# Two halves of the images run one behind the other after attention, with half of a depthwise convolution as diagonal matmuls

### What is the reference?

```python
x = patches @ W.T + b                       # tokens
# layer 0: attention of 16 heads with rope, causal; then
h = bit_linear(x, w1)                       # 8 bits per token row, ternary weights, 256 -> 1024
h = depthwise_conv1d(h, conv_w) + conv_b    # three taps along the 36 tokens of an image
h = silu(h)
x = bit_linear(h, w2)                       # 8 bits: 127 / max|h| of each token, rounded; 1024 -> 256
# layer 1: state space, a circulant transition, diagonal in the frequency domain
h_t = ifft(lambdas * fft(h_{t-1})) + B u_t
y_t = C h_t + D * u_t                       # D * u is the skip product
# then
h = butterfly(x @ W_exp + b_exp); h = gelu(h)
x = butterfly'(h) @ W_con + b_con           # both butterflies are folded into the weights
```

### What was edited?

After attention the tokens run as two halves of 576, cut in the middle of tile 4, so that the work of a tile comes in ten parts. The first half's convolution, quantising, projection, state stage, up and down products are interleaved in every engine's program with the second half's, one stage behind. In eight of the 16 units the whole convolution is three accumulating fp32 products on TensorE with diagonal matrices of the taps, whose result goes through silu straight from PSUM; the other eight have both side taps on VectorE, and GpSimd does none. VectorE does all the scaling and rounding of the hidden activations, reading the scales from PSUM. The skip product is two more products with diagonal matrices that accumulate into the bank of the state product. The down weights are folded between the two halves. Several buffers are laid elsewhere so that the halves don't overwrite each other.

```diff
 
+PARTS = [*((j, 0, P) for j in range(4)), (4, 0, P // 2), (4, P // 2, P), *((j, 0, P) for j in range(5, NT))]
+HALF_PARTS = len(PARTS) // 2
+PARTS_OF_GROUP = [3, 5, 8, 10]
+PART_TILES = [(0, 3), (3, 5), (4, 7), (7, NT)]
+BATCHES = [(0, 2), (2, 4), (4, 5), (5, 6), (6, 8), (8, 10)]
+
+
 UP_PARTS = [(0, NTOK // 2 // P * P), (NTOK // 2 // P * P, NTOK)]
 UP_GROUPS = [(0, 4), (4, 6), (6, NT)]
-UP_TURNS = {0: 4, 6: 2, 7: 1, 8: 2}
-
-DOWN_BLOCKS = {2 * HC - 3.5: (0, 1), 2 * HC - 3: (2,), 2 * HC - 2.5: (3,), 2 * HC - 2: (4, 5), 2 * HC - 1.5: (6, 7)}
-
-
-DVE_TAPS = (2, 4, 6, 15)
-POOL_TILES = [1, 3, 4, 5, 7, 8]
-ACT_TILES = [7, 8]
-SCALE_BATCHES = [(0, NTOK // 2 // P), (NTOK // 2 // P, 6), (6, NT)]
-MIX_AFTER = (3, 5, 7, 9)
-TILES_AFTER = {3: LN_GROUPS[2], 6: LN_GROUPS[3]}
+EARLY = 4
+
+
+UNIT_BLOCK = [0, 1, 2, 3, 4, 5, 7, 6] * 2
+PE_UNITS = (1, 3, 5, 6, 9, 11, 13, 14)
+PE_BLOCKS = (1, 3, 5, 7)
+TILES_AFTER = {4: LN_GROUPS[2], 6: LN_GROUPS[3]}
 
...
             def convolve(n):
-                m = n % HC
+                m = UNIT_BLOCK[n]
                 a = conv_a[n % 3].rearrange("p (i t) -> p i t", t=T)
                 y = conv_y[n % 3].rearrange("p (i t) -> p i t", t=T)
-                if n in DVE_TAPS:
-                    dve.wait_ge(S["f1_y0"], n + 1)
-                    step(stt(y[:, :, 1:T], a[:, :, 0:T - 1], cw[:, m, 0:1], y[:, :, 1:T], ALU.mult, ALU.add))
-                else:
-                    dve.wait_ge(S["f1_y1"], pool_taps_before(n) + 1)
+                dve.wait_ge(S["f1_y0"], mixed_units_before(n) + 1)
+                step(stt(y[:, :, 1:T], a[:, :, 0:T - 1], cw[:, m, 0:1], y[:, :, 1:T], ALU.mult, ALU.add))
                 inc(stt(y[:, :, 0:T - 1], a[:, :, 1:T], cw[:, m, 2:3], y[:, :, 0:T - 1], ALU.mult, ALU.add), "f1_y")
...
-            def quantise_hidden(j):
-                tile = slice(j * P, j * P + P)
-                if j in POOL_TILES:
-                    dve.wait_ge(S["q_mul"], POOL_TILES.index(j) + 1)
-                else:
-                    dve.wait_ge(S["ms_sb"], 1 + [lo <= j < hi for lo, hi in SCALE_BATCHES].index(True))
-                    if j >= 2:
-                        dve.wait_ge(*rounded(S, j - 2))
-                    step(tt(q_tmp[j % 2], h2[:, :, tile], inv_rows[:, tile].unsqueeze(1).broadcast_to([P, HC, P]), ALU.mult))
-                inc(ts(hq[:, :, tile], q_tmp[j % 2], ROUND, ROUND, ALU.add, ALU.subtract), "q2_ok")
-
...
+            def quantise_hidden(p):
+                _, _, cols = place(p)
+                size = cols.stop - cols.start
+                dve.wait_ge(S["ms_ps"], 1 + batch_of(p))
+                if p >= 2:
+                    dve.wait_ge(S["q2_ok"], p - 1)
+                if p == HALF_PARTS:
+                    dve.wait_ge(S["f2_ps"], HALF_PARTS)
+                n = inc(tt(q_tmp[p % 2][:, :, 0:size], h2[:, :, cols],
+                           turn[1][:, scale_columns(p)].unsqueeze(1).broadcast_to([P, HC, size]), ALU.mult), "q_mul")
+                dve.wait_ge(S["q_mul"], n)
+                first = 2 * GT * (p // HALF_PARTS)
+                inc(ts(hq[:, :, cols.start - first:cols.stop - first], q_tmp[p % 2][:, :, 0:size], ROUND, ROUND, ALU.add, ALU.subtract), "q2_ok")
+
...
+
+            convolve(8)
+            largest(0)
             largest(1)
+            token_scales(0)
+            largest(2)
             quantise_hidden(0)
             quantise_hidden(1)
             token_scales(1)
             quantise_hidden(2)
+            token_scales(2)
             add_projection(0)
-            largest(2)
             quantise_hidden(3)
             add_projection(1)
-            token_scales(2)
             quantise_hidden(4)
             add_projection(2)
             add_projection(3)
-            quantise_hidden(5)
             add_projection(4)
-            quantise_hidden(6)
-            add_projection(5)
-            rotate_back(0)
-            add_projection(6)
-            add_projection(7)
-            rotate_forth(0)
-            add_projection(8)
-            rotate_back(1)
-            rotate_forth(1)
-            add_states(0, 4)
-            rotate_back(2)
-            rotate_back(3)
-            rotate_forth(2)
-            rotate_forth(3)
-            add_states(4, NT)
-
 
             dve.wait_ge(S["ld_down"], 16 * LOGB)
             inc(paths(down_u, down_tab, False), "dbf_u")
-            for j in range(NT):
-                dve.wait_ge(S["dn_ps"], j + 1)
-                dve.wait_ge(S["hb_ok"], j + 1)
-                inc(tt(u[:, j, :], rows[j % 2][:, 0:D], h[:, j, :], ALU.add), "dn_o")
+            dequantise(10)
+            dequantise(11)
+            convolve(10)
+            rotate_back(0)
+            dequantise(12)
+            rotate_forth(0)
+            convolve(12)
+            rotate_back(1)
+            add_state(0)
+            add_state(1)
+            rotate_forth(1)
+            dequantise(13)
+            dequantise(14)
+            add_state(2)
+            add_state(3)
+            add_state(4)
+            dequantise(15)
+            convolve(15)
+
+            largest(3)
+            largest(4)
+            token_scales(3)
+            largest(5)
+            token_scales(4)
+            quantise_hidden(5)
+            quantise_hidden(6)
+            quantise_hidden(7)
+            token_scales(5)
+            add_projection(5)
+            quantise_hidden(8)
+            add_projection(6)
+            quantise_hidden(9)
+            add_projection(7)
+            add_projection(8)
+            add_projection(9)
+            add_down(0)
+            rotate_back(2)
+            rotate_forth(2)
+            add_down(1)
+            add_state(5)
+            add_state(6)
+            rotate_back(3)
+            add_down(2)
+            rotate_forth(3)
+            add_state(7)
+            add_state(8)
+            add_state(9)
+            for j in range(3, NT):
+                add_down(j)
...
+            def taps(n):
+                k = PE_BLOCKS.index(UNIT_BLOCK[n])
+                pe.wait_ge(S["f1_a"], n + 1)
+                if n < HC:
+                    pe.wait_ge(S["dg_ok"], k + 1)
+                    if n == PE_UNITS[0]:
+                        pe.wait_ge(S["cm_ok"], 4)
+                    else:
+                        pe.wait_ge(S["f1_h2"], PE_UNITS[pe_units_before(n) - 1] + 1)
+                a = conv_a[n % 3].rearrange("p (q i t) -> p q i t", q=2, t=T)
+                banks = tap_banks(n)
+                y = banks.rearrange("p q (i t) -> p q i t", t=T)
+                for q in range(2):
+                    mm(banks[:, q, :], taps_dg[:, k, 1, :], conv_a[n % 3][:, q * GT:(q + 1) * GT], start=True, stop=False)
+                    mm(y[:, q, :, 1:T], taps_dg[:, k, 0, :], a[:, q, :, 0:T - 1], start=False, stop=False)
+                    ins = mm(y[:, q, :, 0:T - 1], taps_dg[:, k, 2, :], a[:, q, :, 1:T], start=False, stop=True)
+                inc(ins, "dg_y")
+
...
+            def states(p):
+                _, part, cols = place(p)
+                bank = state_bank(p)
+                pe.wait_ge(S["spec_ok"], -(-cols.stop // GT))
+                pe.wait_ge(S["l3_t"], HALF_PARTS * (1 + p // HALF_PARTS))
+                if p == 0:
+                    pe.wait_ge(S["skip_ok"], 1)
+                if p >= 2:
+                    pe.wait_ge(S["cf_h"], p - 1)
+                for c in range(2):
+                    mm(bank[part], spec[c][:, cols], cf[:, c, :], start=c == 0, stop=False)
+                for c in range(DC):
+                    ins = mm(bank[part, c * P:c * P + P], xT[:, c, cols], skip_dg[:, c, :], start=False, stop=c == DC - 1)
+                inc(ins, "cf_ps")
...
                     pe.wait_ge(S["dbf_u"], 1)
                     pe.wait_ge(S["ld_cb"], 16 * HC)
-                    pe.wait_ge(S["cf_h"], NT)
+                    pe.wait_ge(S["fwd_g"], 2)
                 if b >= 2:
                     pe.wait_ge(S["dbf_w"], b - 1)
...
+                pe.wait_ge(S["dbf_w"], HC)
+                pe.wait_ge(S["up_g"], HC if j < EARLY else 2 * HC)
+                if j == 0:
+                    pe.wait_ge(S["f1_a"], 2 * HC)
+                    pe.wait_ge(S["f1_h2"], 14)
+                if j == EARLY:
+                    pe.wait_ge(S["fwd_g"], G)
+                if 2 <= j < EARLY or j >= EARLY + 2:
                     pe.wait_ge(S["dn_o"], j - 1)
                 for m in range(HC):
-                    ins = mm(rows[j % 2][:, 0:D], h2[:, m, j * P:j * P + P], con_w[:, m, :], start=m == 0, stop=m == HC - 1)
+                    ins = mm(down_bank(j), h2[:, m, j * P:j * P + P], con_w[:, m, :], start=m == 0, stop=m == HC - 1)
                 inc(ins, "dn_ps")
+
+            input_turn(0, HALF_TILES[0])
+            expand(0)
+            expand(1)
+            mix_con(0)
+            mix_con(1)
+            expand(2)
+            mix_con(2)
+            mix_con(3)
+            taps(1)
+            for n in range(3, HC + 2):
+                if n in TILES_AFTER:
```

(292 more changed lines are left out.)

419 lines of the change are left out of this document (191 added, 228 removed).

### What does the profiler show before the change?

The page is one execution under the profiler, slowest core; times in us unless marked ns, Lnnn a source line. Parts: engine busy times, 40 slices in busy tenths (PEclk is TensorE's granted clock), DMA queues, the critical chain, the costliest instruction groups (busy, mean ns, idle before and its releaser), DMA issues.

```text
span 327.8 us, 5306 instructions
## 1 busy us (share of the span) xinstructions
PE 245.1 (75%) x2035; PEld 182.6 (56%) x2035; DVE 212.7 (65%) x394; ACT 140.9 (43%) x271; POOL 110.1 (34%) x152
## 2 busy tenths in 40 slices
PE   4999899608778979674441626675567999999996
PEld 3788777406566768552220414454353556778885
DVE  0287669857976938979689889979689760001111
ACT  1022597704555763696785620045305255350000
POOL 1041236270300003331353335387969674000000
PEclk9999999966997999978575555589977899999999
DMA  6986006100460000000000900000400000001001
GB/s 210 417 336 200 0 1 190 52 17 2 78 181 6 5 2 0 2 1 0 0 0 0 127 4 0 0 0 0 127 2 0 0 1 3 0 0 34 32 32 48
DMA packets 10341, 17.30 MB, mean 53 GB/s; under 512 B 1869, under 2 KB 7501, under 8 KB 9805
## 3 DMA queue, kind: packets, MB, share of 16 engines
q1 hardware_dynamic: 10316, 16.97, 17.6%
HBM read 13.69 MB, written 1.18 MB: 45 GB/s over the span
## 4 chain that ended last, share of the span: by engine, by line
PE 43%; DVE 28%; DMA 8%; ACT 7%; issue 7%; POOL 5%; SPq 2%; ACTq 0%; DVEq 0%
PE rows L1114 9%; PE wide L1092 8%; DMA region_e<-in_up 5%; DVE region_r L493 4%; DVE inv_rows L500 3%; PE turn L726 3%; DMA region_x<-in_x 3%; DVE region_r L481 3%; PE rows L1034 3%; PE rows L726 2%; PE rows L815 2%; DVE region_r L567 2%; PE wide L803 1%; DVE region_r L564 1%; DVE stat L298 1%
## 5 line engine op out<-in xcount | busy, mean ns | idle before, releaser
L1124 ACT ACTIVATE u<-h,shift,rstd 128x256 f32<-128x256 f32 x36 | 19.3, 593 | 46.1 <-POOL shift L1400 46.1
L629 DVE TENSOR_TENSOR u<-rows,h 128x256 f32<-128x256 f32 x9 | 3.8, 425 | 53.7 <-PE rows L1114 53.7
L1092 PE MATMUL wide<-xT,w_up 128*128 128x320 f32 (+1 forms) x96 | 35.8, 520 | 0.6 <-ACT xT L1131 0.6
L1114 PE MATMUL rows<-region_e,region_h 128*128 128x256 f32 x144 | 31.2, 379 | 0.0
L1114 PEld LDWEIGHTS rows<-region_e,region_h 128*128 128x128 f32 x144 | 27.4, 190 | 3.8
L1456 POOL TENSOR_TENSOR region_r<-region_r 128x560 f32<-128x560 f32 x12 | 17.0, 1420 | 31.6 <-ACT region_r L1280 31.5
L1394 POOL TENSOR_SCALAR rs<-mv 128x2 f32<-128x2 f32 (+2 forms) x15 | 5.4, 362 | 63.3 <-DVE mv L299 63.0
L1092 PEld LDWEIGHTS wide<-xT,w_up 128*128 128x128 f32 x96 | 18.9, 202 | 12.5 <-issue 7.8
L1356 ACT ACTIVATE region_h<-wide,up_bias 128x512 f32<-128x512 f32 (+1 forms) x16 | 11.8, 739 | 19.6 <-PE wide L1092 19.5
L962 PE MATMUL wide<-xT,w1q 128*128 128x288 bf16 x64 | 14.6, 383 | 7.2 <-DVE region_r L481 6.5
L726 PE MATMUL rows<-region_w,region_x 128*128 128x256 f32 x60 | 16.3, 435 | 4.9 <-DMA region_w<-in_w_tok 4.9
(11 more groups left out here) (194 smaller groups left out, 586.2 us busy)
## 6 DMA issues: line engine op xcount, KB each, us to landing
region_x<-in_x SPq DMA_DIRECT2D x9, 384.0 KB, 11.2
out<-u SPq DMA_DIRECT2D x9, 128.0 KB, 1.7
region_e<-in_w_exp SPq DMA_DIRECT2D x1, 1028.0 KB
w_up<-in_w SPq DMA_DIRECT2D x1, 1024.0 KB, 9.0
region_e<-in_w SPq DMA_DIRECT2D x1, 1024.0 KB, 11.2
region_e<-in_ssm SPq DMA_DIRECT2D x1, 1024.0 KB
region_r<-region_e SPq DMA_DIRECT2D x8, 128.0 KB
region_e<-in_w_con SPq DMA_DIRECT2D x1, 1024.0 KB, 5.0
```

The source lines that it names most:

```text
L1092: ins = mm(bank, w_up[:, k, m * P:m * P + P], xT[:, k, t0 + q * size:t0 + (q + 1) * size], start=k == 0, stop=k == DC - 1)
L1114: ins = mm(rows[j % 2][:, 0:D], h2[:, m, j * P:j * P + P], con_w[:, m, :], start=m == 0, stop=m == HC - 1)
L1124: inc(act.activation(u[:, j, :], h[:, j, :], ACT.Identity, bias=shift[:, j:j + 1], scale=rstd[:, j:j + 1]), "lnq_x" if s == 1 else "ln_x")
```

### How fast was the old version?

| | |
|---|---|
| time, median of 3 runs | 331.39 us (330.79 to 331.56) |
| profiled execution, its own time | 330.07 us |
| span of the profile | 327.8 us |
| mean granted clock of TensorE | 0.87 of full speed |
| busy: PE | 245.1 us, 75% |
| busy: DVE | 212.7 us, 65% |
| busy: ACT | 140.9 us, 43% |
| busy: POOL | 110.1 us, 34% |
| chain that ended last, by engine | PE 43%, DVE 28%, DMA 8%, ACT 7%, issue 7%, POOL 5% |

### Faster or slower?

Slower: a run takes 9.1% more time than it did.

The changed kernel takes 362.51 us (median of four runs, 359.43 to 365.74) against 331.48 us; the ratio is 1.091, 95% interval 1.0835 to 1.0984. It is slower by 31 us. The profiled execution's own time is 363.22 us, its span 361.0 us.

What follows compares the result with a forecast made beforehand. VectorE was taken to set the pace from 118 to 257 us and TensorE from there to the end; 331.4 - 35 (products leaving the end) + 20 (longer stretch ahead) = 316 us, range 303 to 328.

Steps and rivals of the forecast that it cites:

- the strongest counter-case: TensorE's program order: waits of one half's products hold up the other, stalls of 35 us or more, 335 us; slower 0.10.
- The gain at the end: TensorE-bound last stretch: only the second half's up and down products stay, about 36 us instead of 71, 35 us less.
- The cost ahead of it: VectorE-bound stretch after attention, 118 to 257 us before: grows by 20 us through added work, chain latency and joints.
- 3 us of VectorE's work: Stretch ahead of the end: scaling and moved-in down paths and output additions, less convolution savings, net some 3 us more.
- the chain at the end of the second half: Mean and variance to first rotation, 7 us through GpSimd, ScalarE and TensorE, occurring twice there: about 14 us.
- 3 us for all joints between the halves: Handovers between the halves in the stretch ahead of the end: 3 us added.
- nothing for the diagonal products: Convolution on TensorE: 48 matmuls of 288 fp32 columns, 0.39 us each or 19 us, fit into idle time.
- TensorE's idle 56 us: Stretch from 118 to 257 us: TensorE's idle time, claimed to take in the 19 us of diagonal products.
- The scaling multiply on VectorE: Six tiles move from GpSimd to VectorE ahead of the end: 6 x 1.22 us = 7.3 us more.
- savings elsewhere: VectorE's convolution: four of 20 additions fall away, 3.8 us less; some tenths less for each of the rest.

### Why was the prediction wrong?

The forecast was 316 us (303 to 328): 35 us less at the end, 20 us more ahead of it. The kernel takes 362.5 us. The direction was wrong, and the strongest counter-case, 335 us, was still too low.

- **The gain at the end was right.** 35 us less were expected, because the first half's up and down products leave the end; the end went from 71 to 40.3 us, 31 us less.
- **The cost ahead of it was the step that failed.** A growth by 20 us was expected: 3 us of VectorE's work, 14 us for the chain at the end of the second half, 3 us for all joints between the halves, and nothing for the diagonal products. The stretch grew from 139 to 202.7 us, 64 us. VectorE's work in it grew by 6.8 us, its idle time from 20 to 77 us. So the terms that failed are the 3 us for joints and the nothing for the products: the four longest kinds of VectorE's waits, 54 us together, all end at a TensorE product, several of them behind tap products or the other half's up products in program order. Exchanges of order gave back 10 us; the rest of the waiting moved on to the next product. The forecast had such waits only as a counter-case.
- **The chain at the end was nearly right.** The link from a mean and variance through GpSimd, ScalarE, transposes and frequency products takes 7 us, as forecast. In the second half's state stage, where 14 us of waiting had been set, VectorE is idle 18.3 us (283 to 320.7 us). The other 59 us of idle time lie ahead of it: 24.5 us in the first half's convolution, 12.6 us in the second half's, 12.2 us at the second half's maxima and projections, the rest ahead of the convolution (7.0 us) and in the first half's quantising (2.6 us).
- **TensorE's idle time was spent twice.** The forecast put 19 us of diagonal products into TensorE's idle 56 us, and in a separate term took TensorE's busy time at the end from 68 to 36 us, which moves 32 us into the same stretch. Added up that is 83 + 19 + 32 = 134 us for TensorE beside VectorE's 122 us, in a stretch forecast at 159 us. Measured were 150 us for TensorE and 125.5 us for VectorE in 202.7 us. Neither is near full, so it is not the amount of work alone. Even without the diagonal products TensorE was busy 131 us, 16 us more than the 115 us that the other two terms give; the skip product, which the forecast left out, is some 4 us of it.
- **The diagonal products were mis-sized.** The row's mean of 0.43 us is for one of two overlapping rows that each fp32 product has in the trace. A product of 288 columns took 0.47 us from start to start at the full clock, so the 48 are 22.7 us and not 19 us, and six of them stood ahead of an expansion that VectorE waited for. In the kernel before, the changed convolution with its products cost 13.9 us (345.6 against 331.65 us); with it went a block of products that mix the down weights, which stands ahead of the expansions; its share was not measured. In the halves the changed convolution adds 6 to 7 us: 361.8 against 354.9 us with the convolution as before. Leaving 32 of the 48 out gave back about 7 us.
- **The scaling multiply on VectorE was counted at the right work, 7.3 us, but set off against savings elsewhere.** Done alone, without halves, the move of scaling and rounding cost 8.7 us (339.4 against 330.75 us). In the trace 4.5 us of it are VectorE's work and the rest is waiting.

Each half walks through the whole chain. The second half alone, from its first maxima to its last addition of a state product, took 67.3 us with VectorE busy 41.0 us. In the kernel before, a stretch of 74.6 us holds the same stages for all nine tiles (but for the first half's maxima) with VectorE busy 64.7 us. These two stretches read, the changed kernel first:

```profile
248.90:316.20 67.30, 58.98 (x241) 39.27 (x241) 40.99 (x75) 18.40 (x38) 11.43 (x20) 0.90 0.02 6
```

```profile
190.40:265.00 74.60, 50.40 (x197) 31.81 (x198) 64.70 (x107) 21.70 (x39) 49.76 (x56) 0.76 0.05 14
```

The main cause of the loss is the split into halves with what had to move along. With the convolution of the kernel before and no diagonal products it still took 354.9 us, 24.1 us more than before. In its trace the end is 31 us shorter and the stretch ahead of it 55 us longer; of these 55 us VectorE works 13 us and waits 43 us. The changed convolution is the remaining 6 us. Of the 24 us, 8.7 us is what the scaling costs in the kernel without halves. The other 15 us are the split's own part only by subtraction, since no run has the halves without the moved scaling and skip product. In another cut, program order is about a third of the loss: with four exchanges of order and no work added or taken away the changed kernel took 351.7 us, 10 us less. The halves with the convolution as before went from 354.9 to 350.0 us when the second half's maxima no longer stood behind the first half's up products.

Open: the skip product on TensorE was not run by itself. It adds 20 fp32 products of 128 columns of about 0.22 us, 4.4 us of TensorE's work on the way of the state products, and is part of the 15 us. The products that mix the down weights, in one block near the start of the convolution, were not run by themselves either. That the rest is the length of the chain is read from the traces; no run shortened the chain alone.

The Trainium skill, Perfetto Trace Analysis (Optimization Strategy), says that a kernel whose busiest engine changes over time may gain by interleaving those regimes. This trace agrees as far as the end is concerned (71 to 40.3 us) and shows the price: half the tokens took nearly as long through the later VectorE stages (67 us) as all of them had (75 us).

### What carries over to other kernels?

Before two stages are laid over each other, add up every engine's work in the shared stretch once, with all that moves in; if a second engine's sum comes near the first's, the busiest engine's time is no longer an estimate of the length. Splitting a stage in two halves the work of a chain through four engines but not its latency, so price the chain from end to end for each half, at every place where one half hands over to the other, and ask what fills it. In a queue that runs in order, put the small product that another engine waits for ahead of the large ones that nobody waits for yet; here that was worth 5 to 10 us.

### What did the runs show of the hardware?

- An fp32 product shows as two matmul rows in the trace, and the two overlap. The 48 tap products are 96 rows of 0.40 us at a granted clock of 1.00, but a product of 280 or 288 columns took 0.47 us from one start to the next; it took 0.93 us where the chip granted half the clock (168 to 171 us of the changed kernel). So one row's mean is too low as a product's price (0.40 us) and twice the mean too high (0.80 us); take it from start to start.
- VectorE was faster where GpSimd was quiet, in operations with both inputs in SBUF: the rotation's addition of 576 elements went from 1298 ns in the mean to 758 ns, the scan from 1614 to 1358 ns. The kernel before shows it in itself: the same addition took 2.35 us while GpSimd ran a multiply of 1024 elements beside it (221.4 us) and 0.76 us where GpSimd had small operations only (231.7 us). Dequantising, with one input in PSUM, stayed at 753 and 755 ns. The Trainium skill, SBUF — State Buffer (Who interferes with whom), says that a VectorE instruction with two SBUF inputs contends with a GpSimd instruction that reads SBUF, and one with at most one SBUF input outside the two-port modes does not; the trace agrees. It didn't pay for the work moved the other way: with the scaling alone on VectorE the kernel lost 8.7 us.
